# GroupNorm and attention on eight cores: the sum of N with the high passes of its last two chunks ahead of their low passes, and another place for one low part on VectorE

### What is the reference?

```python
xg = x.reshape(b, G, c // G, n)                     # x: (16, 512, 32, 32) f32, G = 8
mean, var = xg.mean(axis=(2, 3)), xg.var(axis=(2, 3))
xn = ((xg - mean) * rsqrt(var + EPS)).reshape(b, c, n) * gamma[:, None] + beta[:, None]
q = einsum('oc,bcn->bon', wq, xn) + bq[:, None]
k = einsum('oc,bcn->bon', wk, xn) + bk[:, None]
v = einsum('oc,bcn->bon', wv, xn) + bv[:, None]
attn = softmax(einsum('bci,bcj->bij', q, k) * c ** -0.5, axis=-1)
out = einsum('bcj,bij->bci', v, attn)
out = einsum('oc,bcn->bon', wp, out) + bp[:, None]
return x + out.reshape(b, c, h, w)
```

### What was edited?

N's chunks 2 and 3 are no longer taken one after the other. Before, TensorE did chunk 1's high pass, both group sums, chunk 1's low passes, then chunk 2, then chunk 3 bank by bank with all three passes. Now it finishes chunk 1, and then come the first group sum, chunk 2's high pass, the second group sum, chunk 3's high pass, chunk 2's low passes, and chunk 3's low passes bank by bank. The order within M is the same as before. On VectorE the low part of N's chunk 1 is written between the statistics of the image's chunks 1 and 2; the first three reads of M's banks (`m_in`) are each put later or in its place. The number of instructions and their shapes are the same.

```diff
--- before.py
+++ after.py
@@ -267,32 +267,46 @@
                 return pe.matmul(banks[t][:, :], l[:, first + k, tile(t)], r[:, first + k, H:2 * H],
                                  start=(k == 0 and m == 0), stop=(k == CT - 1 and m == 2))
 
-            def weight_chunk(banks, first, k, hi_ready, lo_ready, filled):
-                pe.wait_ge(hi_ready, k + 1)
-                if k < CT - 1:
-                    for m in range(3):
-                        if m == 1:
-                            if first == VP and k == 1:
-                                group_sum(0, 0)
-                                group_sum(0, 1)
-                            pe.wait_ge(lo_ready, k + 1)
-                        for t in range(CT):
-                            weight_step(banks, first, k, t, m)
-                else:
-                    pe.wait_ge(lo_ready, k + 1)
-                    for t in range(CT):
-                        for m in range(3):
-                            last = weight_step(banks, first, k, t, m)
-                        last.then_inc(filled, 1)
+            def weight_pass(banks, first, k, m):
+                for t in range(CT):
+                    weight_step(banks, first, k, t, m)
+
+            def last_chunk(banks, first, passes_left, filled):
+                for t in range(CT):
+                    for m in passes_left:
+                        last = weight_step(banks, first, CT - 1, t, m)
+                    last.then_inc(filled, 1)
 
             pe.wait_ge(warm_ready, 1)
             for n in range(WARM_UPS):
                 pe.matmul(n_banks[3][:, :], warm[:, 0:P], warm, start=True, stop=True)
             pe.wait_ge(mean_filled, P // GC)
-            for k in range(CT):
-                weight_chunk(m_banks, QK, k, qk_hi_ready, qk_lo_ready, m_filled)
-            for k in range(CT):
-                weight_chunk(n_banks, VP, k, vp_hi_ready, vp_lo_ready, n_filled)
+            for k in range(CT - 1):
+                pe.wait_ge(qk_hi_ready, k + 1)
+                weight_pass(m_banks, QK, k, 0)
+                pe.wait_ge(qk_lo_ready, k + 1)
+                weight_pass(m_banks, QK, k, 1)
+                weight_pass(m_banks, QK, k, 2)
+            pe.wait_ge(qk_lo_ready, CT)
+            last_chunk(m_banks, QK, (0, 1, 2), m_filled)
+
+            for k in range(2):
+                pe.wait_ge(vp_hi_ready, k + 1)
+                weight_pass(n_banks, VP, k, 0)
+                pe.wait_ge(vp_lo_ready, k + 1)
+                weight_pass(n_banks, VP, k, 1)
+                weight_pass(n_banks, VP, k, 2)
+            group_sum(0, 0)
+            pe.wait_ge(vp_hi_ready, 3)
+            weight_pass(n_banks, VP, 2, 0)
+            group_sum(0, 1)
+            pe.wait_ge(vp_hi_ready, 4)
+            weight_pass(n_banks, VP, 3, 0)
+            pe.wait_ge(vp_lo_ready, 3)
+            weight_pass(n_banks, VP, 2, 1)
+            weight_pass(n_banks, VP, 2, 2)
+            pe.wait_ge(vp_lo_ready, 4)
+            last_chunk(n_banks, VP, (1, 2), n_filled)
 
             def image(b, more):
                 first = JOBS * b
@@ -609,15 +623,15 @@
             vp_lo(0)
             channel_stats(0, 0)
             channel_stats(0, 1)
-            m_in(0)
+            vp_lo(1)
             channel_stats(0, 2)
             channel_stats(0, 3)
+            m_in(0)
             channel_means_out(0)
             m_in(1)
             group_mean_in(0)
-            vp_lo(1)
+            m_in(2)
             group_var_in(0)
-            m_in(2)
             vp_lo(2)
             scale_shift(0)
             dve.wait_ge(norm_step, NORM_STEPS)
```

### Where does the old version spend its time?

The page is one execution under the profiler, slowest core; times in us unless marked ns, Lnnn a source line. Parts: engine busy times, 40 slices in busy tenths (PEclk is TensorE's granted clock), DMA queues, the critical chain, the costliest instruction groups (busy, mean ns, idle before and its releaser), DMA issues.

```text
span 303.7 us, 3352 instructions; the slowest of 8 cores (301.3 to 303.7 us)
## 1 busy us (share of the span) xinstructions
PE 291.8 (96%) x1265; PEld 239.7 (79%) x1265; DVE 215.3 (71%) x415; ACT 108.4 (36%) x159; POOL 2.3 (1%) x7
## 2 busy tenths in 40 slices
PE   6994999999999999999999999999999999999994
PEld 4773888888888888888888888888888888888882
DVE  2579877998589999997898422122899899972232
ACT  3352824212239634722800122222396256300000
POOL 0001000000000000001000000000000000000000
PEclk9997899999999999999999999999999999999999
DMA  6997504064000000003401710000000000033311
GB/s 172 311 339 212 176 7 132 2 197 148 0 2 1 1 0 2 0 0 118 151 11 42 191 46 0 0 2 0 0 0 2 0 1 3 0 125 122 101 69 69
DMA packets 9232, 20.93 MB, mean 69 GB/s; under 512 B 1024, under 2 KB 1280, under 8 KB 9216
## 3 DMA queue, kind: packets, MB, share of 16 engines
q1 hardware_dynamic: 9216, 20.72, 21.8%
HBM read 16.52 MB, written 4.19 MB: 68 GB/s over the span
## 4 chain that ended last, share of the span: by engine, by line
PE 89%; DMA 5%; DVE 3%; SPq 2%; issue 0%; DVEq 0%
PE bank L357 29%; PE bank L332 29%; PE bank L343 14%; PE bank L303 14%; DMA x_in<-x 5%; PE bank L267 3%; DVE stats L496 1%; SPq L153 1%; SPq L159 0%; SPq L156 0%; DVE at_lo L471 0%; DVE aux L720 0%; DVE aux L716 0%; DVE m_lo L471 0%; DVE mean_var L498 0%
## 5 line engine op out<-in xcount | busy, mean ns | idle before, releaser
L357 PE MATMUL bank<-at_hi,yz_hi 128*128 128x512 f32 x128 | 50.0, 390 | 0.0
L357 PE MATMUL bank<-at_lo,yz_hi 128*128 128x512 f32 x128 | 49.8, 389 | 0.0
L357 PE MATMUL bank<-at_hi,yz_lo 128*128 128x512 f32 x128 | 49.8, 389 | 0.0
L332 PE MATMUL bank<-xn_hi,yz_hi 128*128 128x512 f32 x128 | 49.8, 389 | 0.0
L332 PE MATMUL bank<-xn_lo,yz_hi 128*128 128x512 f32 x128 | 49.8, 389 | 0.0
L332 PE MATMUL bank<-xn_hi,yz_lo 128*128 128x512 f32 x128 | 49.8, 389 | 0.0
L411 ACT ACTIVATE score<-bank,r_col 128x512 f32<-128x512 f32 x32 | 21.7, 685 | 37.7 <-PE bank L332 25.9
L471 DVE TENSOR_TENSOR at_lo<-score,at_hi 128x512 fp32r<-128x512 f32 (+1 forms) x37 | 27.8, 755 | 8.0 <-ACT at_hi L370 8.0
L416 ACT ACTIVATE score<-score 128x512 f32<-128x512 f32 x32 | 20.0, 625 | 25.9 <-DVE score L691 25.9
L429 ACT ACTIVATE yz_hi<-bank,u_col 128x512 fp32r<-128x512 f32 x16 | 11.0, 690 | 49.6 <-PE bank L303 49.6
L668 DVE TENSOR_TENSOR bank<-score,bank 128x512 f32<-128x512 f32 x24 | 16.6, 691 | 16.3 <-ACT score L411 15.8
(11 more groups left out here) (84 smaller groups left out, 418.6 us busy)
## 6 DMA issues: line engine op xcount, KB each, us to landing
x_in<-x SPq DMA_DIRECT2D x8, 512.0 KB, 10.0
aux<-x SPq DMA_DIRECT2D x16, 256.0 KB, 3.8
out<-aux SPq DMA_DIRECT2D x15, 256.0 KB, 2.6
score<-w_qk SPq DMA_DIRECT2D x4, 512.0 KB, 7.6
aux<-w_vp SPq DMA_DIRECT2D x3, 512.0 KB, 13.7
score<-wq_t SPq DMA_DIRECT2D x1, 1024.0 KB, 12.7
score<-wk_t SPq DMA_DIRECT2D x1, 1024.0 KB, 5.8
score<-wp SPq DMA_DIRECT2D x1, 1024.0 KB, 6.0
```

The costliest lines, as they stand in the source:

```text
L332: last = pe.matmul(acc(first + S0 + n)[:, :], l, r, start=(k == 0 and m == 0), stop=(k == CT - 1 and m == 2))
L357: last = pe.matmul(acc(first + V0 + n)[:, :], l, r, start=(k == 0 and m == 0), stop=(k == NT - 1 and m == 2))
```

### What were the times without the change?

| | |
|---|---|
| time, median of 3 runs | 305.42 us (305.29 to 347.14) |
| profiled execution, its own time | 305.48 us |
| its span on the slowest core, core 0 | 303.7 us (cores 301.3 to 303.7 us) |
| TensorE busy | 291.8 us, 96% |
| VectorE busy | 215.3 us, 71% |
| ScalarE busy | 108.4 us, 36% |
| chain that ended last | TensorE 89%, DMA 5%, VectorE 3% |
| TensorE waited for group sums' input (sum_lo) | 4.1 us, 2 times |
| TensorE waited for the warm-up tile (xn_lo, at the start) | 1.5 us, once |
| TensorE waited for the first high part (at_hi) | 1.3 us, once |
| TensorE waited for a low part (at_lo) | 0.6 us, once |
| mean granted TensorE clock of core 0 | 0.987 |

### Did it help?

Change in run time: -0.55%.

The changed kernel takes 303.47 us (median) against 305.29 us: ratio 0.9945, 95% interval 0.9927 to 0.9962, a gain of 1.8 us. The profiled execution took 303.32 us, its span is 301.5 us on core 3, the slowest (299.5 to 301.5 us).

A forecast was written before the change was run, and what follows sets the result against it. TensorE was taken as the limit, idle only around the group sums, with VectorE limiting Y's start after the change. Y 4.1 us earlier, less 0.8 us for low clock, leaves 3.3 us: 305.4 - 3.3 = 302.1 us, range 300.9 to 303.9 us.

The forecast's parts named there:

- TensorE alone sets the end, and what counts is its waits at the sums: Whole span: TensorE is the limit, busy 96%, and waits only around the two group sums, nearly six microseconds.
- After the change VectorE is the limit, with eight matmuls behind the fourth low part: Ahead of Y: fourth low part ready near 31.5 us, eight matmuls left, 1.8 us at full clock.
- The forecast's 4.1 us: Start of Y: 33.4 us instead of 37.47 us, before the deduction for low clock.
- Idle time costs clock: TensorE around the sums: mean granted clock 0.73 from 22.5 to 30 us; four matmuls take 2.08 us against 1.07 us.
- 0.8 us off for low clock after the change: TensorE's broken-up stretch around the sums: some low clock expected, about 0.8 us taken off the 4.1 us.
- Sums 0.6 us later: VectorE's image statistics end about 0.6 us later: 1.22 us of low part put in, 0.64 us taken out.
- Scale and shift 0.4 us earlier: VectorE behind the sums: scale and shift come about 0.4 us earlier, despite the later statistics.
- 0.54 us earlier between the sums: VectorE between the two sums: one m_lo of 0.68 us instead of a low part of 1.22 us.
- Slower by a clock that stays low into Y (about 314 us): Last eight matmuls and Y's first forty-eight at half clock: about 13 us more, 4.1 us offset; slower by over 2%: 0.02.

The follow-up runs named there:

- the fillers: Kernel before, with 13 surplus matmuls (chunk 0's high pass added to N again) in TensorE's waits around the two group sums: 302.64 and 302.87 us.
- the other instruction beside the power: Changed kernel with the third read of M's bank put back behind var_g, so it runs beside GpSimd's power: only the trace read, power 1.01 us.

### Why the prediction's range and direction were right, and its sum was not

The prediction said 302.1 us, a gain of 3.3 us, with 300.9 to 303.9 us as the range. The changed kernel takes 303.47 us, a gain of 1.8 us. The main cause of the gain is that TensorE no longer comes last ahead of Y. Y needs the fourth low part of N's operands from VectorE and eight matmuls behind it. Before, it started 6.54 us behind the start of that low part (mean of the cores), because TensorE still had 32 matmuls to do after its waits and did part of them at half clock. Now it starts 3.29 us behind it, 3.22 to 3.24 us on seven of the eight cores: TensorE waits there for VectorE. Of the 3.3 us by which TensorE was late, about 2.3 us were low clock and 1.1 us the number of matmuls. The change took off 3.25 us, and VectorE's new order, which made the fourth low part 1.07 us later, took that much back: 2.18 us remain.

- **TensorE alone sets the end, and what counts is its waits at the sums: right.** The 266.2 us from the start of Y to the last instruction are the same in both profiles. The whole difference is the start of Y, 37.47 us against 35.35 us on the slowest cores, and 36.10 us against 33.91 us on the mean.
- **After the change VectorE is the limit, with eight matmuls behind the fourth low part: right.** It is so on seven of eight cores. The forecast's 4.1 us are the distance from TensorE's old start of Y to that new limit on the slowest core; on the mean TensorE's lateness was 3.3 us.
- **Idle time costs clock: right, and it was the larger part.** Before, the 32 matmuls between the sums and Y took 9.52 us on the mean, where 32 x 0.227 = 7.26 us is full speed, so low clock cost about 2.3 us. With the old order kept and 13 surplus matmuls put into the waits around the two sums, the granted clock stayed at 1.00 (2.4 GHz) on all cores from 22.5 to 37.5 us. Y started 2.05 us earlier on the mean, and the kernel took 302.64 and 302.87 us, though none of N's work had been moved. The Trainium skill, in "TensorE: Matmul & The Clock Gate", section "Part 1: The HAM clock gate", says that the default state is the throttled one and that activity releases it. The traces agree in so far as filled waits kept the clock up, and unfilled ones were followed by passes at the lower level (1.2 GHz), up to 2.08 us instead of 1.07 us, on every core of the kernel before.
- **0.8 us off for low clock after the change: nearly unused.** The clock did fall, on five of eight cores (0.73 to 0.80 from 22.5 to 30 us), as the prediction expected. But moving 16 matmuls of N into the waits had left TensorE so little to do behind them that the loss fell into its wait for the fourth low part: on one such core 1.6 us were lost in two passes, and it still waited 0.52 us. Only one core lost anything by it, 0.5 us. Why three cores kept their clock isn't shown; waits of 1.34 us stand on cores of both kinds.
- **What the moved work is worth.** The 16 matmuls are 3.6 us at full clock, but only about 1.1 us of it could show before VectorE became the limit: 4.41 us from the fourth low part to Y with the fillers, 3.29 us with the change. With only TensorE reordered, chunk 1's low passes going behind chunk 3's high pass, the kernel took 302.64 and 302.83 us. With only VectorE's half, the clock fell (0.70 from 22.5 to 30 us and 0.85 from 30 to 37.5 us on one undisturbed core) and Y started at 36.74 us there, against 36.95 us before.
- **Sums 0.6 us later: mis-sized; 1.12 us.** The prediction put in the second low part (1.22 us) and took out a read of M's bank (0.64 us). That read was not taken out: it went from between the statistics to behind them and still stands ahead of the first sum's input, which starts 0.44 us later behind the last statistics on all cores. The prediction also left out that the second low part needs ScalarE's second high part, and that ScalarE writes this one only behind four reads of M, which wait for M's last chunk. Before, VectorE needed that high part only 5 to 6 us after it was written. Now it stood idle for it for 0.61 us on the mean and 2.32 us on the core that was slowest. Against this, 0.47 us of waiting for the image's transfers went away. With the read of M's bank put back ahead of the low part, the first sum came at 24.68 us instead of 25.02 us and Y at 33.49 us instead of 33.91 us on the mean.
- **Scale and shift 0.4 us earlier: wrong; the fourth low part came 1.07 us later.** The two terms named, 0.6 us later and 0.54 us earlier between the sums, give no gain together; the 0.4 us would need a further term, which the prediction does not name. And of the 0.54 us only 0.05 us arrived: scale started 2.76 us behind the second sum on the mean instead of 2.80 us. The rest was lost to GpSimd. Its power took 1.85 us on every core instead of 1.01 us, and scale waited 0.98 us for it. With a read of M's bank (one operand in PSUM, one in SBUF) under way on VectorE at the start of the power, instead of a low part with two SBUF operands, it took 1.01 us again and the wait was gone. The Trainium skill, in "SBUF — State Buffer", section "Who interferes with whom", says that a VectorE instruction with two SBUF inputs contends with a GpSimd instruction that reads SBUF. The trace agrees: the power that starts under the low part at 28.85 us ends 0.9 us behind that low part, at 30.70 us. The two VectorE instructions also differ in size, and no run separates that from their operands.
- **Slower by a clock that stays low into Y (about 314 us): did not happen.** The lowest granted clock in the changed profile is 0.73 and 0.81 in two stretches of one core, and Y started at 34.22 us there.

Together: the forecast for the fourth low part was off by about 1.5 us (0.4 us earlier against 1.07 us later on the mean), and the deduction of 0.8 us was nearly unused and made up for half of that. That is luck: without the deduction the same sum gives 301.3 us, 2.2 us too low. What stays open is how much time each repair of VectorE's order gives. With the read of M's bank put back, the undisturbed cores had a mean span of 299.7 us against 300.5 us in the changed kernel, but on another chip; with the other instruction beside the power it was 300.2 us against 300.4 us, on one chip, which is within the scatter of the cores (about 1 us).

### What carries over to other kernels?

When TensorE stands idle around small matmuls that wait for another engine, compare the duration of the passes behind the wait with those ahead of it: here low clock cost about 2.3 us on the mean after the waits had ended, and independent matmuls in the gap, even useless ones, got most of it back. Useful ones do more: they leave less to do behind the wait, so that a low clock there can cost nothing, as on four cores of the changed kernel. Before an instruction is put ahead in an in-order engine, follow its input through the engine that writes it; its new wait is inherited by all that stands behind it. Count an instruction as taken out only when it has gone from ahead of the result that matters. And look at which VectorE instruction runs while GpSimd does a tiny one on the critical chain.

### What did the runs show that was not expected?

A GpSimd power over 128x4 elements takes 1.01 us or 1.85 us, the same to 0.01 us on all cores, by which VectorE instruction is under way at its start. In the kernel before a low part also ran beside the power, but began after it, and the power stayed at 1.01 us.
